# A loop of three turns with the others written out, and matmuls on zeros at both ends, in a pre-norm layer of attention and a ternary linear map

## The chip, the cores and the metric

The kernel runs on one core of one Trainium2 chip, in one launch. The metric is device time in microseconds (us): 209.9 is the median of two runs of the kernel before, which took 209.47 and 210.34. The reader meets five compute engines: TensorE (PE: matmuls and transposes; PEld are its weight loads), VectorE (DVE), ScalarE (ACT), GpSimd (POOL) and SyncE (SP), which here only issues DMAs.

## What is computed

The input x has 8 batches of 256 tokens with 256 channels, all fp32. Cut to what matters:

```python
h   = layernorm(x)                                  # no scale, no shift
qkv = h @ w_qkv + b_qkv                             # 256 -> 768; 16 heads of 16
q, k = q*cos + rotate_half(q)*sin, k*cos + rotate_half(k)*sin
s   = where(causal, q @ k.T / 4, -9e15)             # per head, 256 x 256
x   = x + softmax(s) @ v @ w_o + b_o
h   = layernorm(x)
x   = x + h @ (ternary(w_f) * mean|w_f|).T + b_f    # ternary: clip(round(w / mean), -1, 1)
```

Batches are independent of each other. The heads are small: 16 channels each, so one product of a head uses few rows of TensorE and eight of them are laid side by side.

## The kernel before, in words

**Order.** Nothing plans the work. For each engine the program lists its instructions in the order in which they are issued, and semaphores join the engines: an instruction that waits holds up all that stands behind it on its engine. `do(z, step)` issues a step for batch z where there is such a batch, and nothing otherwise; `pair` does so for two batches; `once` issues a step in one turn only. The Python loop over `turn` is written out when the program is built, so it leaves no loop on the chip. `wait(engine, semaphore, n)` issues a wait only where n is positive, and `engine.wait_ge` issues it always.

**Steps of a batch z**, in order of dependence. Layernorm: statistics (VectorE), deviation (GpSimd), normalise (ScalarE), `xn_transpose` (TensorE, four transposes), and a split of the result into a high and a low half (`xn_high` on ScalarE, `xn_low` on VectorE), so that each fp32 product is three matmuls: high by high, high by low, low by high. Projections: `qk_project(z, 0)` and `(z, 1)` for q and k, `v_project(z)`, each of twelve matmuls. In the trace, a matmul's name shows the moving operand first: `xn_h,w_h` belongs to q and k (L817 to L819), `w_h,xn_h` to v (L830 to L832). Rotation: products on VectorE, sums on GpSimd for q and on VectorE for k. SyncE spreads the rotated rows by DMA into `q_t` and `k_t`, of which there are three slots.

**Sessions.** Attention needs the row maximum before the exponential. So the scores of a batch are computed twice. First as scores (`mask` and `score`, tile `score_ps`, L839 and L848), of which VectorE only takes the negated maximum of each row (`maxima`, L639). Six such pieces make a batch. The maxima are transposed (`maxima_transpose`, L909), copied by ScalarE (`max_t_copy`, L447) and moved by a DMA (`move_maxima`) into a spare row of `q_t`. Then the scores are computed again, transposed and with the maximum as an extra row (`score_t`, L860, tile `scoret_ps`), so that the exponential on ScalarE (`exps`, L453) already gives what the product with v needs. `session(a, b, m)` issues piece m (0 to 5) of the scores of batch a together with piece m of the transposed scores of batch b = a - 1, woven into one another. The text calls it session (a,b,m); b is `-` where there is none. The even and odd pieces of a batch's scores alternate between two buffers only where the other kind of session is absent: for batch 0 the scores use `scoret_ps` as their second buffer, and for batch 7 the transposed scores use `score_ps`. Otherwise session m + 1 waits until VectorE has taken the maxima of session m.

**After the exponential** GpSimd clears what lies above the diagonal (`causal`). `values(b, g)`, g from 0 to 3, multiplies by v into `pv_ps` (L931), with a column of ones that gives the row sums; `o_copy` (ScalarE) takes two groups at a time; `o_transpose` (L944) transposes back; `normalise_attention` (VectorE) divides. Then `attn_transpose` (L953), a split into high and low, `attn_project` (L968 to L970), `residual`, the second layernorm, `xn2_transpose`, a split, `ternary_linear` (L982 and L983, eight matmuls), `output` on VectorE (L680) and `store` by DMA. `o_transpose(c)` waits until `output` of batch c - 1 is done. The last batch goes through the steps behind `o_transpose` in two halves of 128 tokens, which use the tile `a_ps`.

**Turns.** Turn t issues sessions (t-3,t-4,1) to (t-3,t-4,5), the projections of batches t-2 and t-1, values of batch t-4, the end of batch t-5, and at its end session (t-2,t-3,0) and `o_transpose(t-4)`. A turn is counted in this text from one session 0 to the next: turn 4 from (1,0,0) to (2,1,0), turn 8 from (5,4,0) to (6,5,0), turn 10 up to (8,7,0), where batch 8 doesn't exist. Turns 3 to 8 are a loop, and turns 9 to 11 are written out.

**Zeros.** `keep_warm(n)` issues n matmuls of 512 columns on a tile of zeros, whose results nobody reads. Before, there are 19, at the start: 14 before the first transpose and 5 before the first projection.

## Time and profile before

| | |
|---|---|
| median of the runs | 209.9 us |
| the profiled execution | 209.53 us, of which the span from first to last instruction is 207.8 |
| TensorE (PE) | 182.8 us busy, 88% |
| its weight loads (PEld) | 141.8 us, 68%, beside the matmuls |
| VectorE (DVE) | 150.7 us, 73% |
| ScalarE (ACT) | 102.6 us, 49% |
| GpSimd (POOL) | 93.6 us, 45% |
| mean granted TensorE clock | 0.983 of full speed |
| instructions | 6163 |
| DMA | 11.21 MB, mean 54 GB/s |

Times in the trace count from the start of the span. Busy time of TensorE overlaps itself: a matmul's record runs until it has drained, while the next one is issued already, so start times tell more than durations where matmuls follow each other. A row of a timeline may stand for several like instructions (x8); what stands in brackets at its end is how long the engine was idle ahead of it and which instruction released it.

### The profile page before, as it was taken

Reading aid. Unit: us, or ns where it says so; the run is one execution under the profiler, and the core shown is the slowest. Engines: PE = TensorE matmul, PEld = TensorE weight load, DVE = VectorE, ACT = ScalarE, POOL = GpSimd, SP = SyncE. Lnnn points to the kernel's source line nnn. Section 1 sums busy time; section 2 is a strip of 40 time slices with the busy share of each in tenths; the row PEclk is TensorE's granted clock in tenths of the full one; section 3 lists DMA queues with packets and bytes.
Section 4 is the critical chain, followed back from the end, with each engine's and each line's share of the span. In section 5 each row is a group of like instructions: output and inputs, shape, how many; then the busy total and the mean of one; then the engine's idle time right before and its main releaser. Section 6 shows DMA issues by size and latency. Waiting matters only on the chain.

```text
span 207.8 us, 6163 instructions
## 1 busy us (share of the span) xinstructions
PE 182.8 (88%) x2569; PEld 141.8 (68%) x2569; DVE 150.7 (73%) x285; ACT 102.6 (49%) x149; POOL 93.6 (45%) x159
## 2 busy tenths in 40 slices
PE   7679977779999999999999999999899898898634
PEld 2268855657787787778777877788677676675423
DVE  0488986679899959995999599939994867331443
ACT  2593211676345933583368335834364555466220
POOL 1713302353357625662567246704583347158170
PEclk9999999999999999999999999999999999999985
DMA  6993110001000310030102010201030000300101
GB/s 211 317 313 106 54 47 11 0 30 52 28 3 3 104 42 15 3 104 19 39 3 101 6 50 3 90 17 54 2 101 11 0 3 3 104 2 3 50 2 50
DMA packets 11148, 11.21 MB, mean 54 GB/s; under 512 B 1264, under 2 KB 10608, under 8 KB 11120
## 3 DMA queue, kind: packets, MB, share of 16 engines
q1 hardware_dynamic: 10832, 10.03, 14.6%
q10 hardware_dynamic: 288, 0.79, 1.1%
q8 instruction: 20, 0.33, 0.7%
q14 instruction: 8, 0.07, 0.1%
HBM read 4.39 MB, written 2.10 MB: 31 GB/s over the span
## 4 chain that ended last, share of the span: by engine, by line
PE 59%; DVE 20%; POOL 5%; issue 5%; ACT 4%; DMA 3%; SPq 2%; DVEq 0%; POOLq 0%; ACTq 0%
DVE neg_max L639 12%; PE pv_ps L931 10%; PE score_ps L848 10%; PE scoret_ps L860 7%; PE score_ps L839 4%; PE a_ps L830 3%; PE a_ps L817 3%; ACT probs L453 2%; DMA bias_v<-in_b_v 2%; POOL probs L333 2%; POOL x_bias L341 2%; PE c_ps L953 2%; DVE rope_c L623 2%; PE c_ps L982 2%; PE a_ps L819 2%
## 5 line engine op out<-in xcount | busy, mean ns | idle before, releaser
L453 ACT ACTIVATE probs<-scoret_ps 128x1024 f32<-128x1024 f32 x45 | 46.1, 1024 | 61.8 <-PE scoret_ps L860 61.8
L333 POOL TENSOR_SCALAR_AFFINE_SELECT probs<-probs 128x512 f32<-128x512 f32 (+1 forms) x48 | 38.7, 813 | 56.4 <-ACT probs L453 56.2
L639 DVE TENSOR_REDUCE neg_max<-score_ps 128x4 f32<-128x1024 f32 (+1 forms) x45 | 54.8, 1217 | 11.8 <-PE score_ps L848 11.0
L860 PE MATMUL scoret_ps<-q_t,k_t 32*128 32x256 f32 (+1 forms) x480 | 51.2, 341 | 0.0
L848 PE MATMUL score_ps<-k_t,q_t 31*128 31x128 f32 (+1 forms) x480 | 50.4, 337 | 0.0
L860 PEld LDWEIGHTS scoret_ps<-q_t,k_t 32*128 32x128 f32 x480 | 35.1, 185 | 0.3 <-DMA q_t<-max_t 0.2
L848 PEld LDWEIGHTS score_ps<-k_t,q_t 31*128 31x128 f32 x480 | 33.8, 186 | 0.1
L931 PE MATMUL pv_ps<-probs,v 128*32 128x128 f32 (+1 forms) x512 | 25.8, 330 | 0.2 <-ACT o_t L457 0.2
L839 PE MATMUL score_ps<-mask_bf,shift_bf 32*128 32x128 bf16 (+1 forms) x360 | 14.6, 199 | 9.3 <-DVE neg_max L639 7.9
L817 PE MATMUL a_ps<-xn_h,w_h 128*128 128x256 f32 x64 | 19.4, 303 | 1.8 <-DVE xn_l L609 1.8
L931 PEld LDWEIGHTS pv_ps<-probs,v 128*32 128x32 f32 x512 | 13.9, 109 | 10.1 <-issue 3.2
L839 PEld LDWEIGHTS score_ps<-mask_bf,shift_bf 32*128 32x128 bf16 x360 | 8.6, 92 | 17.9 <-DVE neg_max L639 14.0
L299 POOL TENSOR_SCALAR rstd<-mean_var 128x2 f32<-128x2 f32 (+1 forms) x17 | 3.3, 195 | 33.3 <-DVE mean_var L595 32.7
L819 PE MATMUL a_ps<-xn_l,w_h 128*128 128x256 f32 x64 | 18.0, 281 | 0.0
L818 PE MATMUL a_ps<-xn_h,w_l 128*128 128x256 f32 x64 | 18.0, 281 | 0.0
L349 POOL TENSOR_TENSOR x_bias<-x,linear_bias 128x512 f32<-128x512 f32 (+1 forms) x9 | 10.4, 1156 | 10.2 <-DVE x L663 10.2
L817 PEld LDWEIGHTS a_ps<-xn_h,w_h 128*128 128x128 f32 x64 | 12.0, 188 | 4.2 <-issue 3.2
L623 DVE SCALAR_TENSOR_TENSOR rope_c<-a_ps,bias_qk,const 128x256 f32<-128x256 f32 x32 | 13.9, 476 | 1.3 <-PE a_ps L819 1.2
L625 DVE SCALAR_TENSOR_TENSOR rope_s<-a_ps,bias_qk,const 128x256 f32<-128x256 f32 x32 | 13.9, 475 | 0.0
L680 DVE SCALAR_TENSOR_TENSOR xs<-c_ps,wf_scale,x_bias 128x512 f32<-128x512 f32 x7 | 5.3, 750 | 10.5 <-PE c_ps L983 10.5
L457 ACT COPY o_t<-pv_ps 128x512 f32<-128x512 f32 x16 | 9.3, 580 | 6.8 <-PE pv_ps L931 6.8
L818 PEld LDWEIGHTS a_ps<-xn_h,w_l 128*128 128x128 f32 x64 | 12.1, 189 | 0.0
(116 smaller groups left out, 375.4 us busy)
## 6 DMA issues: line engine op xcount, KB each, us to landing
xs<-in_L_attn_x SPq DMA_DIRECT2D x8, 256.0 KB, 6.3
q_t<-roped SPq DMA_DIRECT2D x16, 128.0 KB, 2.1
k_t<-roped SPq DMA_DIRECT2D x16, 128.0 KB, 2.1
out_y<-xs SPq DMA_DIRECT2D x7, 256.0 KB, 2.2
wqkv<-in_w_qkv ACTq DMA_DIRECT2D x2, 384.0 KB, 4.2
const<-in_consts SPq DMA_DIRECT2D x2, 256.0 KB, 5.0
wf<-in_w_f SPq DMA_DIRECT2D x1, 256.0 KB, 5.2
wo<-in_w_o SPq DMA_DIRECT2D x1, 256.0 KB, 5.5
```

What stands on the lines that cost most here:

```text
L333: nc.gpsimd.affine_select(out=blk, in_=blk, compare_op=ALU.is_ge, fill=0.0, base=0, pattern=[[0, blk.shape[1]], [1, P]], channel_multiplie ...
L453: nc.scalar.activation(probs[m // THIRDS][:, m % THIRDS], scoret_banks(b, m)[:], ACT.Exp).then_inc(exp_done, 1)
L623: nc.vector.scalar_tensor_tensor(rope_c[:, j, e], half[e], offset[e], cos_tab, ALU.add, ALU.mult)
L625: last = nc.vector.scalar_tensor_tensor(rope_s[:, j, e], half[1 - e], offset[1 - e], sin_tab, ALU.add, ALU.mult)
L639: nc.vector.tensor_reduce(neg_max[:, t, first:first + 2, heads.start:heads.stop], score_banks(a, m)[:].rearrange("p g (h k) -> p g h k", k ...
L817: mm(dst, w_h[:, c, cols], xn_h[:, c, :], start=c == 0, stop=False)
L818: mm(dst, w_l[:, c, cols], xn_h[:, c, :], start=False, stop=False)
L819: last = mm(dst, w_h[:, c, cols], xn_l[:, c, :], start=False, stop=c == C - 1)
L839: mm(score_banks(a, m)[:, gg].rearrange("p (h k) -> p h k", k=keys)[:, :, cols], shift_bf[rows, P - ROWS * (strip + 1):2 * P - ROWS * (str ...
L848: made = mm(score_banks(a, m)[:, gg, i * keys:(i + 1) * keys], q_t[a % SLOTS][rows, u, t * P:(t + 1) * P], k_t[a % SLOTS][rows, u, 0:keys] ...
L860: made = mm(scoret_banks(b, m)[:, gg, i * width:(i + 1) * width], k_t[b % SLOTS][rows, u, t * P:(t + 1) * P], q_t[b % SLOTS][rows, u, t * ...
L931: last = mm(pv_ps[VW * i:VW * (i + 1), base + t * P:base + S], v[b % SLOTS][:, t, 4 * g + i, :], src, start=t == 0, stop=t == 1)
```

## The change

It does four things. The loop runs over turns 5 to 7 instead of 3 to 8 on all engines, and the turns that left it are written out with their steps in another order. Matmuls on zeros are added: 28 instead of 19 ahead of the first projection, 13 more among the sessions of batch 0, 11 among the sessions (8,7,m), and 18 behind the last values product. They now write to tiles that are free at their place (`pv_ps`, `a_ps`, `scoret_ps`), behind a wait that holds for that. The order of turns 9 to 11 changes. And where a wait's number is always positive, the plainer `wait_ge` replaces `wait`, which issues the same.

The order of TensorE, and the new functions:

```diff
-            def keep_warm(n):
+            def keep_warm(dst, n):
                 for _ in range(n):
-                    mm(c_ps[:], zeros_bf[:, 0:P], zeros_bf[:], start=True, stop=True)
+                    mm(dst, zeros_bf[:, 0:P], zeros_bf[:], start=True, stop=True)
 
             def start_warm(n):
                 pe.wait_ge(zeros_made, 1)
-                keep_warm(n)
+                keep_warm(pv_ps[:], n)
+
+            def stay_warm(n):
+
+                pe.wait_ge(rope_mul, 2 * B)
+                keep_warm(a0_ps[:], n)
+
+            def end_warm(n):
+
+                pe.wait_ge(causal_done, SESSIONS * B)
+                keep_warm(scoret_ps[:, 0], n)
 
             def ternary_scale():
                 pe.wait_ge(wf_step, 1)
                 pe.wait_ge(ones_made, 1)
+                pe.wait_ge(attn_bias_made, 1)
                 mm(c_ps[:, D:D + 1], ones[:], wf_abs[:, 0:1], start=True, stop=True).then_inc(wf_sum_ps, 1)
...
-            start_warm(14)
+            start_warm(20)
             do(0, xn_transpose)
-            start_warm(5)
+            start_warm(8)
             do(0, qk_project, 0)
             do(0, qk_project, 1)
             do(0, v_project)
             do(1, xn_transpose)
             value_bias()
+            do(1, qk_project, 0)
+            do(1, qk_project, 1)
+            pair(0, -1, session, 0)
+            pair(0, -1, session, 1)
+            start_warm(2)
+            do(1, v_project)
+            pair(0, -1, session, 2)
+            start_warm(2)
+            pair(0, -1, session, 3)
+            start_warm(2)
+            do(2, xn_transpose)
+            pair(0, -1, session, 4)
+            start_warm(2)
+            pair(0, -1, session, 5)
+            do(2, qk_project, 0)
+            do(0, maxima_transpose)
+            do(2, qk_project, 1)
+            start_warm(5)
+            pair(1, 0, session, 0)
+            pair(1, 0, session, 1)
+            do(2, v_project)
+            pair(1, 0, session, 2)
+            pair(1, 0, session, 3)
+            do(3, xn_transpose)
+            do(0, values, 0)
+            pair(1, 0, session, 4)
+            do(3, qk_project, 0)
+            pair(1, 0, session, 5)
+            do(0, values, 1)
+            do(1, maxima_transpose)
+            do(0, values, 2)
             ternary_scale()
-            do(1, qk_project, 0)
-            pair(0, -1, session, 0)
-            for turn in range(3, 9):
+            do(0, values, 3)
+            pair(2, 1, session, 0)
+            do(0, o_transpose)
+            for turn in range(5, 8):
...
+            pair(5, 4, session, 1)
+            do(3, attn_transpose, 0)
+            do(6, qk_project, 1)
+            pair(5, 4, session, 2)
+            do(3, attn_project, 0)
+            pair(5, 4, session, 3)
+            do(6, v_project)
+            pair(5, 4, session, 4)
+            do(4, values, 0)
+            do(7, xn_transpose)
+            pair(5, 4, session, 5)
+            do(4, values, 1)
+            do(3, xn2_transpose, 0)
+            do(5, maxima_transpose)
+            do(4, values, 2)
+            do(4, values, 3)
+            do(3, ternary_linear, 0)
+            pair(6, 5, session, 0)
+            do(4, o_transpose)
             pair(6, 5, session, 1)
+            do(7, qk_project, 0)
+            pair(6, 5, session, 2)
             do(4, attn_transpose, 0)
             do(7, qk_project, 1)
-            pair(6, 5, session, 2)
+            pair(6, 5, session, 3)
             do(4, attn_project, 0)
-            pair(6, 5, session, 3)
+            pair(6, 5, session, 4)
             do(5, values, 0)
-            pair(6, 5, session, 4)
-            do(7, v_project)
+            do(5, values, 1)
             pair(6, 5, session, 5)
-            do(5, values, 1)
             do(4, xn2_transpose, 0)
             do(6, maxima_transpose)
             do(5, values, 2)
@@ -1041,38 +1215,50 @@
             do(5, attn_transpose, 0)
             pair(7, 6, session, 2)
             do(5, attn_project, 0)
+            do(6, values, 0)
             pair(7, 6, session, 3)
-            do(6, values, 0)
-            do(6, values, 1)
+            do(7, v_project)
             pair(7, 6, session, 4)
             do(5, xn2_transpose, 0)
+            do(6, values, 1)
             pair(7, 6, session, 5)
+            do(6, values, 2)
             do(5, ternary_linear, 0)
-            do(6, values, 2)
             do(7, maxima_transpose)
             do(6, values, 3)
             do(6, o_transpose)
+            stay_warm(3)
             pair(8, 7, session, 0)
+            stay_warm(2)
             do(6, attn_transpose, 0)
             pair(8, 7, session, 1)
+            stay_warm(2)
             pair(8, 7, session, 2)
+            stay_warm(2)
             do(6, attn_project, 0)
             pair(8, 7, session, 3)
+            stay_warm(2)
             pair(8, 7, session, 4)
-            pair(8, 7, session, 5)
             do(7, values, 0)
             do(7, values, 1)
+            pair(8, 7, session, 5)
             do(6, xn2_transpose, 0)
             do(7, values, 2)
+            do(7, values, 3)
+            end_warm(3)
             do(6, ternary_linear, 0)
-            do(7, values, 3)
             do(7, o_transpose)
             do(7, attn_transpose, 0)
             attn_transpose(7, 1)
+            end_warm(3)
             do(7, attn_project, 0)
+            end_warm(2)
             attn_project(7, 1)
+            end_warm(6)
             do(7, xn2_transpose, 0)
+            end_warm(2)
             xn2_transpose(7, 1)
+            end_warm(2)
             do(7, ternary_linear, 0)
             ternary_linear(7, 1)
```

ScalarE at the end, where the second half's normalisation now stands behind the first half's split, and `v_copy(7)` behind `max_t_copy(7)`:

```diff
             do(5, second_normalise, 0)
             do(6, exps, 4)
             do(5, xn2_high, 0)
+            do(6, o_copy, 0)
             do(6, exps, 5)
             do(7, max_t_copy)
+            do(7, v_copy)
...
+            do(7, o_copy, 0)
             do(6, second_normalise, 0)
-            do(7, o_copy, 0)
+            do(7, exps, 5)
             do(6, xn2_high, 0)
-            do(7, exps, 5)
             do(7, o_copy, 1)
             do(7, attn_high, 0)
             attn_high(7, 1)
             do(7, second_normalise, 0)
+            do(7, xn2_high, 0)
             second_normalise(7, 1)
-            do(7, xn2_high, 0)
```

VectorE in turn 9, where both rotary products of batch 7 now stand between the maxima:

```diff
+            do(6, maxima, 0)
+            do(4, normalise_attention, 0)
+            do(4, normalise_attention, 1)
+            do(6, maxima, 1)
+            do(7, rope_products, 0)
+            do(6, maxima, 2)
+            do(4, attn_low, 0)
+            do(7, rope_products, 1)
+            do(6, maxima, 3)
+            do(4, residual, 0)
```

On GpSimd and SyncE the written out turns carry the same steps. GpSimd fills its constants ahead of the first deviation, and adds the bias of batches 3 to 7 a step or two elsewhere between the masks.

**How the rows move.** First TensorE from session (0,-,2) on, that is its queue among the first sessions, where nothing but scores of batch 0 and projections stands. `mask_bf` rows are the masks of a session and `k_t,q_t` rows its scores; `const,xn` is the transpose of a batch's normalised input. Before:

```order
L839 MATMUL score_ps<-mask_bf,shift_bf 128x2x32 x8
L848 MATMUL score_ps<-k_t,q_t 128x256 x4
L839 MATMUL scoret_ps<-mask_bf,shift_bf 128x4x32 x8
L848 MATMUL scoret_ps<-k_t,q_t 128x128 x8
L839 MATMUL score_ps<-mask_bf,shift_bf 128x2x32 x8
L848 MATMUL score_ps<-k_t,q_t 128x256 x4
L830 MATMUL a_ps<-w_h,xn_h 128x256
```

and now:

```order
L962 MATMUL score_ps<-mask_bf,shift_bf 128x2x32 x8
L971 MATMUL score_ps<-k_t,q_t 128x256 x4
L894 MATMUL pv_ps<-zeros_bf 128x512 x2
L962 MATMUL scoret_ps<-mask_bf,shift_bf 128x4x32 x8
L971 MATMUL scoret_ps<-k_t,q_t 128x128 x8
L894 MATMUL pv_ps<-zeros_bf 128x512 x2
L888 MATMUL a_ps<-const,xn 128x128 x4
L962 MATMUL score_ps<-mask_bf,shift_bf 128x2x32 x8
L971 MATMUL score_ps<-k_t,q_t 128x256 x4
L894 MATMUL pv_ps<-zeros_bf 128x512 x2
L962 MATMUL scoret_ps<-mask_bf,shift_bf 128x2x32 x8
L971 MATMUL scoret_ps<-k_t,q_t 128x256 x4
```

Sessions 2 and 3, neighbours before, now have two zeros between them, and so have 3, 4 and 5; the value projection that stood behind session 4 is gone from there, since it now stands ahead of session 2.

Then TensorE at the start of turn 11, after the output transpose of batch 6 (`const,o_t`), where the sessions hold only transposed scores of batch 7 (`q_t,k_t`). Before:

```order
L944 MATMUL c_ps<-const,o_t 128x128 x4
L944 MATMUL pv_ps<-const,o_t 128x128 x4
L860 MATMUL scoret_ps<-q_t,k_t 128x256 x4
L953 MATMUL c_ps<-const,attn 128x128 x4
L860 MATMUL score_ps<-q_t,k_t 128x128 x8
L860 MATMUL scoret_ps<-q_t,k_t 128x256 x4
L968 MATMUL c_ps<-wo_h,attn_h 128x256
```

and now:

```order
L1067 MATMUL c_ps<-const,o_t 128x128 x4
L1067 MATMUL pv_ps<-const,o_t 128x128 x4
L894 MATMUL a_ps<-zeros_bf 128x512 x3
L983 MATMUL scoret_ps<-q_t,k_t 128x256 x4
L894 MATMUL a_ps<-zeros_bf 128x512 x2
L1076 MATMUL c_ps<-const,attn 128x128 x4
L983 MATMUL score_ps<-q_t,k_t 128x128 x8
L894 MATMUL a_ps<-zeros_bf 128x512 x2
L983 MATMUL scoret_ps<-q_t,k_t 128x256 x4
L894 MATMUL a_ps<-zeros_bf 128x512 x2
L1091 MATMUL c_ps<-wo_h,attn_h 128x256
```

No step has moved here; nine zeros stand between the steps.

Last TensorE at the end of turn 11: `probs,v` rows are the last values products, `wf_t` rows the linear layer of batch 6. Before:

```order
L931 MATMUL pv_ps<-probs,v 32x128 x4
L982 MATMUL c_ps<-wf_t,xn_h 128x256
...
L983 MATMUL c_ps<-wf_t,xn_l 128x256
L931 MATMUL pv_ps<-probs,v 32x256 x4
L931 MATMUL pv_ps<-probs,v 32x128 x4
L944 MATMUL c_ps<-const,o_t 128x128 x4
```

and now:

```order
L1054 MATMUL pv_ps<-probs,v 32x256 x4
L1054 MATMUL pv_ps<-probs,v 32x128 x4
L894 MATMUL scoret_ps<-zeros_bf 128x512 x3
L1105 MATMUL c_ps<-wf_t,xn_h 128x256
...
L1106 MATMUL c_ps<-wf_t,xn_l 128x256
L1067 MATMUL c_ps<-const,o_t 128x128 x4
```

The linear layer of batch 6 has moved behind the last values product, with three zeros ahead of it, and so stands right ahead of the last output transpose.

## Rows read from the trace of the kernel before

**Rows 1.** Windows: stretch, its length, busy time (instructions) by engine, PEclk, DMA share, GB/s.

```profile
61.00:82.00 21.00, 20.56 (x322) 16.59 (x318) 18.02 (x34) 11.54 (x17) 11.15 (x19) 1.00 0.12 41
...
145.00:165.00 20.00, 18.07 (x310) 13.93 (x304) 16.13 (x28) 10.06 (x14) 11.27 (x15) 1.00 0.09 30
165.00:180.00 15.00, 13.37 (x207) 9.63 (x202) 9.21 (x16) 7.13 (x11) 6.82 (x11) 1.00 0.12 38
...
190.00:200.00 10.00, 6.30 (x60) 4.36 (x52) 5.24 (x13) 2.21 (x4) 3.83 (x8) 1.00 0.08 26
200.00:207.80 7.80, 3.31 (x12) 2.31 (x12) 2.01 (x6) 1.83 (x4) 1.83 (x6) 0.56 0.10 35
```

**Rows 2.** Timeline of TensorE, head: start, duration, line, instruction, [idle before <-releaser].

```profile
8.69 0.63 PE L776 MATMUL a_ps<-const,xn 128*128 128x128 f32 x4 [1.67 <-ACT xn L423]
9.16 1.24 PE L782 MATMUL c_ps<-zeros_bf 128*128 128x512 bf16 x5
11.55 0.36 PE L817 MATMUL a_ps<-xn_h,w_h 128*128 128x256 f32 x1 [1.16 <-DVE xn_l L609]
```

**Rows 3.** Operation on tile `zeros_bf`: ns min/median/max, first and last start, form.

```profile
L782 PE MATMUL c_ps<-zeros_bf x19: 379/634/634, 1.4 to 10.0; 128*128 128x512 bf16 x19
```

**Rows 4.** Timeline of TensorE, first sessions.

```profile
21.45 0.28 PE L839 MATMUL scoret_ps<-mask_bf,shift_bf 32*128 32x64 bf16 x8
...
22.60 0.38 PE L817 MATMUL a_ps<-xn_h,w_h 128*128 128x256 f32 x1
...
24.22 0.29 PE L839 MATMUL score_ps<-mask_bf,shift_bf 32*128 32x64 bf16 x8
...
25.09 0.61 PE L848 MATMUL scoret_ps<-k_t,q_t 31*128 31x128 f32 x8
27.17 0.29 PE L839 MATMUL score_ps<-mask_bf,shift_bf 32*128 32x64 bf16 x8 [1.47 <-DVE neg_max L639]
...
32.50 0.39 PE L909 MATMUL scoret_ps<-const,neg_max 128*16 128x128 f32 x2 [0.75 <-DVE neg_max L639]
```

**Rows 5.** Chain of waits in order of time: start, duration, what.

```profile
33.31 1.93 DMA q_t<-max_t
```

**Rows 6.** Timeline of TensorE and VectorE, sessions (1,0,0), (1,0,1) and (2,1,0).

```profile
35.38 0.23 PE L839 MATMUL score_ps<-mask_bf,shift_bf 32*128 32x128 bf16 x2 [0.54 <-DMA q_t<-max_t]
...
36.76 1.23 DVE L639 TENSOR_REDUCE neg_max<-score_ps 128x8 f32<-128x1024 f32 x1 [2.18 <-PE score_ps L848]
...
38.04 0.20 PE L839 MATMUL score_ps<-mask_bf,shift_bf 32*128 32x64 bf16 x2 [1.32 <-DVE neg_max L639]
...
54.46 0.23 PE L839 MATMUL score_ps<-mask_bf,shift_bf 32*128 32x128 bf16 x2
```

**Rows 7.** Timeline of ScalarE and TensorE before session (6,5,0).

```profile
135.65 0.36 ACT L447 COPY max_t<-scoret_ps 16x256 f32<-16x256 f32 x1
...
138.88 0.23 PE L839 MATMUL score_ps<-mask_bf,shift_bf 32*128 32x128 bf16 x2
```

**Rows 8.** Timeline of TensorE and VectorE, turn 11 to the last output transpose.

```profile
178.65 1.13 PE L860 MATMUL scoret_ps<-q_t,k_t 32*128 32x256 f32 x8
...
190.74 0.39 PE L982 MATMUL c_ps<-wf_t,xn_h 128*128 128x256 f32 x1 [0.34 <-DVE xn_l L673]
...
191.89 0.86 PE L931 MATMUL pv_ps<-probs,v 128*32 128x256 f32 x16
...
192.00 0.75 DVE L680 SCALAR_TENSOR_TENSOR xs<-c_ps,wf_scale,x_bias 128x512 f32<-128x512 f32 x1 [1.31 <-PE c_ps L983]
...
193.50 0.63 PE L944 MATMUL c_ps<-const,o_t 128*128 128x128 f32 x4 [0.75 <-ACT o_t L457]
```

**Rows 9.** Timeline of TensorE after the last output transpose.

```profile
195.56 0.44 PE L953 MATMUL a_ps<-const,attn 128*128 128x128 f32 x2 [0.19 <-DVE attn L649]
...
202.31 0.69 PE L953 MATMUL a_ps<-const,xn 128*128 128x128 f32 x2 [1.12 <-ACT xn L423]
...
203.02 0.58 PE L982 MATMUL a_ps<-wf_t,xn_h 128*128 128x256 f32 x1
...
204.72 0.41 PE L983 MATMUL a_ps<-wf_t,xn_l 128*128 128x256 f32 x1
```

More of the change, by code:

```diff
@@ L443, in max_t_copy @@
             def max_t_copy(b):
[L444 removed]
+                act.wait_ge(maxt_ps, b + 1)
                 if b > 0:
@@ L670, in xn2_low @@
             def xn2_low(c, part):
-                wait(dve, xn2h_made, c + part + 1)
+                dve.wait_ge(xn2h_made, c + part + 1)
                 wait(dve, ffn_ps, c)
@@ L732, in _ @@
                 do(turn, xn_low)
-                once(turn == 3, ternary_weights)
                 do(turn - 4, xn2_low, 0)
+            do(3, output, 0)
+            do(6, maxima, 0)
[8 more added lines that the diff above has]
+            do(4, residual, 0)
+            do(4, second_statistics, 0)
+            do(6, maxima, 4)
+            do(7, rope_sum, 1)
+            do(6, maxima, 5)
+            do(4, xn2_low, 0)
             do(4, output, 0)
```

246 lines of the change are left out of this document (170 added, 76 removed).

## The prediction, made before the changed kernel ran

> **What bounds the kernel now.** I read the windows table first, by stage, then the timeline of TensorE with its waits, then VectorE and ScalarE where those waits end. A middle turn keeps TensorE busy 20.56 of 21.0 us [rows 1]: nothing is to be had there, and the change leaves turns 5 to 7 as they were. What can move lies at the two ends. Between 21 and 35 us TensorE waits 1.47 us for a row maximum and 0.75 us for the last one [rows 4]; from 145 to 165 us it is idle 1.93 us, from 165 to 180 us 1.63 us [rows 1]; and after 200 us its mean granted clock is 0.56 of 2.4 GHz, so most of that stretch ran at 1.2 GHz [rows 1]. Over the whole kernel's middle the granted clock is 1.00, so zeros have no clock to win back before 200 us.
>
> A second bound runs through every attention session: TensorE and VectorE alternate on one score buffer. Session (1,0,0) begins at 35.38, its maximum begins at 36.76 and takes 1.23, and session 1 begins at 38.04 [rows 6]: 2.66 us a session, six of them 16.0. After the last maximum a transpose, a copy on ScalarE and a DMA of 1.93 us [rows 5] lead to the next batch's session 0: from 32.50 to 35.38 that is 2.88 [rows 4, 6]. So no turn can be shorter than about 16.0 + 2.9 = 18.8 us, however little TensorE has to do.
>
> **The change, part by part.** All durations are of the profiled execution, 209.53 us (span 207.8 and 1.7 around it); the median of the runs shown is 209.9. A measurement of this kernel tells a difference of about 2% from none: below 205.7 is faster, above 214.1 slower.
>
> *Head, at nothing.* Six more zeros stand before the first transpose, in front of which TensorE waits 1.67 us; three more before the first projection, which waits 1.16 [rows 2]. A zero costs, at full clock, (1.24 - 0.38) / 4 = 0.22 us, from five of them in 1.24 [rows 2] with 0.38 for the last to drain [rows 3]. Six are 1.3, three 0.65: both fit. Without that cover they would cost 1.9. The clock there is not better for them, since the first projection already runs at 0.12 us a matmul (twelve in 1.62, [rows 4]). Loops and the plainer form of wait are written out when the program is built and issue nothing.
>
> *A, start to session (1,0,0).* Counted from session (0,-,1) at 21.45, which the change puts one projection (1.62, from 22.60 to 24.22, [rows 4]) later, while that projection then is no longer behind it. Ahead of the transpose of the maxima TensorE's queue gains four pairs of zeros, 8 x 0.22 = 1.75; the projection (2,0), 1.62; and sessions 2 and 3 drawn apart. Side by side these two took 24.22 to 25.70, 1.48; one alone takes 22.60 - 21.45 = 1.15 [rows 4], so apart they cost 2.30, 0.82 more. Sum 4.2. Against that stand the waits of 1.47 and 0.75 that the queue absorbs: 2.0 remains. Behind it, projection (2,1) (1.62) and five zeros (1.1) with the transpose itself lie under the 2.88 us of copy and DMA, 0.1 over at most. The low end is that the zeros fall into waits that I don't see: 2.0 - 1.75 = +0.2. I take +1.9, near the sum of rows; ends +0.2 and +2.0.
> In the timeline the matmuls of session 3 (25.09) start among those of session 2, and both are through by 25.70 [rows 4]. The Trainium skill, "TensorE: Matmul & The Clock Gate" (Part 3: Packing small matmuls), has weight loads overlap running matmuls only where the row groups differ; sessions 2 and 3 use different halves of the rows, a zero uses all. By that rule, which the two rows bear out, the 0.82 is lost as soon as a zero stands between; without it A would be 1.1 and the time 211.9.
>
> *B, turns 4 to 7.* The projections that moved forward leave turn 4, but turn 4 took 19.08 (35.38 to 54.46, [rows 6]) against the alternation's 18.8: 0.2 to win, and another 0.2 in turn 5, whose order is old but whose VectorE finds one rotary product done already. -0.4; ends -0.6 and 0.
>
> *C, turn 8.* Projection (7,0), 1.62, leaves it. The next session 0 starts at 138.88, right behind TensorE's work, but its maxima are copied only at 135.65, right behind another copy of ScalarE [rows 7]; copy and DMA (0.36 + 1.93, and 0.1 of handing over) let it start at 138.0. So 0.9 of the 1.62 comes back. Ends -1.6 and -0.5 (the maxima themselves half a microsecond later).
>
> *D, turn 9.* It gets projection (7,0) and gives up the value projection of batch 7, the same twelve matmuls: 0. The queue could now close the waits (at best 1.1 of the stretch's 1.93, [rows 1]) or, with both rotary products of batch 7 between the maxima on VectorE, grow by 0.6.
>
> *E, turn 10.* It gets the value projection, 1.6, against 1.63 of waits [rows 1]; two of the three places where work now stands are not where those waits were, so I take +0.5. Three zeros (0.65) then stand behind the output transpose, and session (8,7,0) follows there now without a wait [rows 8]: they are on the path, +0.6. Together +1.1; ends -0.2 (moved work fills waits, and 0.4 of the zeros lies under the DMA) and +1.6.
>
> *F, turn 11.* Eight zeros among the last sessions, 1.75; TensorE waits hardly there. The linear layer of batch 6 goes behind the last values product. That brings the product forward by 190.74 to 191.89, 1.15, and the wait of 0.34 in front: -1.5. But the last output transpose waits for batch 6's output on VectorE, which wants that layer: before, 193.50 - 191.89 = 1.61 from the product's start; now product 0.86, three zeros 0.65, layer 1.15, output 0.75 and 0.05 of handing over [rows 8], 3.46, which is 1.85 more. 1.75 - 1.5 + 1.85 = +2.1, which I take. Low end +0.4, where the eight zeros lie in waits; high end +3.6, where the product can't come forward because its exponential and mask on ScalarE and GpSimd don't.
>
> *G, after the last output transpose.* Fifteen zeros hold TensorE busy between short steps. At 1.2 GHz two transposes took 0.69, at 2.4 GHz 0.44; the eight matmuls of the last layer 203.02 to 204.72 for seven steps, 0.24 each, against 1.15 / 8 = 0.14 in turn 11 [rows 8, 9]. On the path lie one pair of transposes (0.25) and four matmuls (0.4): -0.65. Batch 7's first half no longer waits on ScalarE for the second's normalisation, -0.2; three zeros ahead of the projection come 0.2 too long. -0.6; ends -1.0 and +0.3 (clock stays down and zeros then take twice as long).
> Before, the clock fell while TensorE waited more than it worked: 3.31 busy of 7.8 us after 200 [rows 1]. The same page of the Trainium skill (Part 1) calls the low clock the default, which activity lifts; by that the zeros would do it, by the start of this trace, where zeros alone first ran at half speed and then at full (0.634 against 0.38, [rows 3]), too.
>
> Sum: 1.9 - 0.4 - 0.9 + 0 + 1.1 + 2.1 - 0.6 = **+3.2**, 209.5 + 3.2 = **212.7 us**. All low ends give -3.9 (205.6), all high ends +7.6 (217.1).
>
> **Rivals.**
> R1, slower: the alternation bounds turns 8 to 10 as well, and the projections that were put there don't fall into its gaps but into the stretch between a maximum and the next session. Then C, D and E stand at -0.5, +0.6 and +1.6: +4.7, 214.2. For it: turn 8's next session hangs on a copy, not on TensorE [rows 7]. Against it: idle time of 1.93 and 1.63 in just these turns [rows 1]. It decides if session (8,7,0), 180.35 by my sum, starts later than 181.7.
> R2, the zeros cost nothing: at every place TensorE waits at least as long, because ScalarE or VectorE comes later in the new order. A +0.2, E +0.5, F +0.4: -0.8, 208.7. For it: five zeros fit the DMA wait of A well. Against it: in the rows of before, TensorE doesn't wait among the last sessions, nor at sessions 0 and 1.
> R3: the zeros are too little and the clock falls at the end as before, G at +0.3: 213.6. For it: it fell although TensorE still had work in each step. Against it: zeros lifted it at the start.
> That the change does nothing is out: TensorE issues 51 more matmuls.
>
> **How the numbers follow.** Forecast 0.47, R1 0.32, R2 0.15, R3 0.06. The forecast, R3 and most of R2 lie within 2%: same 0.63. Slower: most of R1 and the upper edge of the forecast, 0.32. Faster needs all low ends at once, the lower edge of R2: 0.05. The range, 207.3 to 216.0, reaches over R2 and past R1 towards F's high end; the all-low and all-high sums stay outside.
>
> **What would show it.** Transposed maxima of batch 0 at 34.4 instead of 32.50; session (1,0,0) at 37.3, (2,1,0) at 56.0 instead of 54.46; turns 5 to 7 at 21.1 each; session (6,5,0) at 139.5; (8,7,0) at 180.35; the last output transpose at 197.3 instead of 193.50; a granted clock near 1.00 after 200 us and 1.2 us, not 2.1, for the last layer. A wait in front of the zeros at sessions 2 to 5, or among the last sessions, would prove A or F wrong; a clock below 1.00 in the middle, everything.

## The result and the profile after

The changed kernel takes 214.05 us (median of 11 runs, 213.92 to 214.4). Against the kernel before, run beside it on the same chip, the ratio is 1.0141, 95% interval 1.011 to 1.0172: slower by 1.1 to 1.7%, which is within the 2% that the prediction called no change. The forecast was 212.7 against 209.9, a ratio of 1.013, with a range up to 216.0.

The two kernels differ in spread as well. The kernel before took 209.47 to 216.77 in ten executions beside it, the changed one 0.5 us from end to end. The comparison leaves out executions that lie more than 1.5% above the kernel's best; the others of before average 214.05 / 1.0141 = 211.1, and the profiled one of 209.53 is among the quickest. So the two profiled executions (spans 207.8 and 212.6) stand 4.8 us apart, and the kernels as measured 3.0. Both numbers need an explanation.

The windows table of the changed kernel, same columns as [rows 1]:

```profile
61.00:82.00 21.00, 20.50 (x320) 16.59 (x319) 16.59 (x30) 11.44 (x18) 11.29 (x18) 1.00 0.12 41
...
145.00:165.00 20.00, 18.46 (x299) 14.30 (x298) 15.46 (x29) 9.30 (x13) 9.76 (x14) 1.00 0.13 43
165.00:180.00 15.00, 13.59 (x218) 10.38 (x219) 9.29 (x13) 8.43 (x13) 7.81 (x11) 1.00 0.01 3
...
190.00:200.00 10.00, 8.25 (x109) 5.49 (x105) 1.82 (x4) 4.75 (x8) 4.87 (x9) 1.00 0.03 11
200.00:207.80 7.80, 5.83 (x31) 3.27 (x31) 4.05 (x12) 2.32 (x5) 3.70 (x10) 1.00 0.08 24
207.80:212.60 4.80, 2.08 (x12) 1.52 (x12) 1.39 (x3) 0.37 (x1) 0.01 (x1) 1.00 0.16 55
```

The middle turn is the same to 0.06 us. The granted clock is 1.00 to the end, where it was 0.56. After 190 us TensorE is busy for 16.2 of 22.6 us, where before it was 9.6 of 17.8.

Where the 4.8 us came in is read from start times. The timeline of TensorE from session (0,-,2) to (2,1,0), to hold against [rows 4] and [rows 6]:

```profile
26.20 0.29 PE L962 MATMUL score_ps<-mask_bf,shift_bf 32*128 32x64 bf16 x8
...
27.37 0.60 PE L894 MATMUL pv_ps<-zeros_bf 128*128 128x512 bf16 x2
27.90 0.40 PE L962 MATMUL scoret_ps<-mask_bf,shift_bf 32*128 32x128 bf16 x8
...
34.54 0.38 PE L1032 MATMUL scoret_ps<-const,neg_max 128*16 128x128 f32 x2
...
37.44 0.23 PE L962 MATMUL score_ps<-mask_bf,shift_bf 32*128 32x128 bf16 x2
...
53.53 0.39 PE L1032 MATMUL scoret_ps<-const,neg_max 128*16 128x128 f32 x2 [0.54 <-DVE neg_max L707]
...
56.46 0.23 PE L962 MATMUL score_ps<-mask_bf,shift_bf 32*128 32x128 bf16 x2 [0.65 <-DMA q_t<-max_t]
```

Sessions 2 and 3 start at 26.20 and 27.90, with zeros at 27.37 between them; in [rows 4] their matmuls are woven. No row up to 34.54 has a wait (a bracket at its end): TensorE's queue sets the time. Against before, the transposed maxima are 2.04 later, session (1,0,0) 2.06, session (2,1,0) 2.00. The last two rows have waits for a maximum and for the DMA of the maxima.

ScalarE's copy of the maxima and session (6,5,0), as in [rows 7]:

```profile
137.54 0.36 ACT L478 COPY max_t<-scoret_ps 16x256 f32<-16x256 f32 x1
...
140.04 0.23 PE L962 MATMUL score_ps<-mask_bf,shift_bf 32*128 32x128 bf16 x2
```

From copy to session it is 2.50, where the prediction had 2.39 for copy and DMA. The session's row has no wait, so TensorE's own steps behind the maxima end at that time too. The lag against before has shrunk to 1.16 us.

The transpose of batch 6 (`const,xn`) in turn 11, before:

```profile
188.68 0.66 PE L953 MATMUL c_ps<-const,xn 128*128 128x128 f32 x4
```

Turn 11 of the changed kernel, on TensorE, then two rows of ScalarE and one of VectorE, to hold against that row and [rows 8]:

```profile
181.25 1.13 PE L983 MATMUL scoret_ps<-q_t,k_t 32*128 32x256 f32 x8
...
193.81 0.66 PE L1076 MATMUL c_ps<-const,xn 128*128 128x128 f32 x4 [0.63 <-ACT xn L454]
...
195.42 0.86 PE L1054 MATMUL pv_ps<-probs,v 128*32 128x256 f32 x16 [0.17 <-POOL probs L343]
...
196.68 0.47 PE L1105 MATMUL c_ps<-wf_t,xn_h 128*128 128x256 f32 x1
...
198.92 0.63 PE L1067 MATMUL c_ps<-const,o_t 128*128 128x128 f32 x4 [0.94 <-DVE xs L748]
...
192.18 0.58 ACT L488 COPY o_t<-pv_ps 128x512 f32<-128x512 f32 x1 [0.43 <-PE pv_ps L1054]
192.66 1.09 ACT L454 ACTIVATE xn<-x,rstd 128x256 f32<-128x256 f32 x2
...
198.02 0.75 DVE L748 SCALAR_TENSOR_TENSOR xs<-c_ps,wf_scale,x_bias 128x512 f32<-128x512 f32 x1 [2.16 <-PE c_ps L1106]
```

Session (8,7,0) is 2.60 late and the last output transpose 5.42, so most is lost between them. The transpose of batch 6 (193.81) has a wait of 0.63 that wasn't there before: it wants ScalarE's normalisation (192.66), which stands behind the copy of batch 7's first values (192.18), and that waits for TensorE. The last values product starts at 195.42, the layer of batch 6 at 196.68, its output at 198.02, and the last output transpose waits 0.94 for that output.

The end, to hold against [rows 9]:

```profile
207.81 0.44 PE L1076 MATMUL a_ps<-const,xn 128*128 128x128 f32 x2 [0.75 <-ACT xn L454]
...
208.33 0.47 PE L1105 MATMUL a_ps<-wf_t,xn_h 128*128 128x256 f32 x1
208.64 0.28 PE L1106 MATMUL a_ps<-wf_t,xn_l 128*128 128x256 f32 x1
208.76 0.29 PE L1105 MATMUL a_ps<-wf_t,xn_h 128*128 128x256 f32 x1
208.88 0.28 PE L1106 MATMUL a_ps<-wf_t,xn_l 128*128 128x256 f32 x1
209.18 0.39 PE L1105 MATMUL a_ps<-wf_t,xn_h 128*128 128x256 f32 x1
...
209.63 0.28 PE L1106 MATMUL a_ps<-wf_t,xn_l 128*128 128x256 f32 x1
```

The last layer takes 208.33 to 209.91 where it was 203.02 to 205.13: once they run, its matmuls start 0.12 apart (208.64, 208.76, 208.88), and the fifth comes at 209.18, when VectorE's split of the second half is through. From the last output transpose to the end of the span it is 13.68 instead of 14.30.

| from | to | before | after | difference | forecast |
|---|---|---|---|---|---|
| start | first projection | 11.55 | 11.79 | +0.24 | 0 |
| first projection | session (1,0,0) | 23.83 | 25.65 | +1.82 | A +1.9 |
| (1,0,0) | (5,4,0), turns 4 to 7 | 82.40 | 82.35 | -0.05 | B -0.4 |
| (5,4,0) | (6,5,0), turn 8 | 21.10 | 20.25 | -0.85 | C -0.9 |
| (6,5,0) | (7,6,0), turn 9 | 20.15 | 20.36 | +0.21 | D 0 |
| (7,6,0) | (8,7,0), turn 10 | 19.62 | 20.85 | +1.23 | E +1.1 |
| (8,7,0) | last output transpose | 14.85 | 17.67 | +2.82 | F +2.1 |
| last output transpose | end of span | 14.30 | 13.68 | -0.62 | G -0.6 |
| | | | | +4.8 | +3.2 |

### The profile page after: what moved, and what is told of

It is laid out like the page before. It is cut to its first block, busy times and chain, and to the rows that moved or that the text cites. A ratio compares the mean times of both kernels' runs of the same rounds, so it can differ in the third digit from the quotient of the medians.

```text
span 212.6 us, 6265 instructions
## 1 busy us (share of the span) xinstructions
PE 193.6 (91%) x2620; PEld 146.0 (69%) x2620; DVE 151.0 (71%) x285; ACT 102.7 (48%) x149; POOL 93.4 (44%) x159
## 4 chain that ended last, share of the span: by engine, by line
PE 60%; DVE 16%; POOL 7%; issue 6%; ACT 4%; DMA 3%; SPq 2%; DVEq 0%; POOLq 0%; ACTq 0%
PE score_ps L971 10%; DVE neg_max L707 8%; PE pv_ps L1054 7%; PE scoret_ps L983 6%; PE score_ps L962 4%; PE a_ps L940 4%; PE a_ps L942 3%; PE a_ps L941 3%; POOL probs L343 3%; DMA bias_v<-in_b_v 3%; ACT probs L484 2%; POOL x_bias L351 2%; PE a_ps L953 2%; PE c_ps L1076 2%; PE c_ps L1105 2%
## 5 line engine op out<-in xcount | busy, mean ns | idle before, releaser
L343 POOL TENSOR_SCALAR_AFFINE_SELECT probs<-probs 128x512 f32<-128x512 f32 (+1 forms) x48 | 38.2, 805 | 68.2 <-ACT probs L484 68.2
L894 PE MATMUL pv_ps<-zeros_bf 128*128 128x512 bf16 x41 | 12.6, 454 | 1.4 <-POOL zeros_bf L304 1.4
L336 POOL TENSOR_TENSOR roped<-rope_c,rope_s 128x256 f32<-128x256 f32 x8 | 5.9, 732 | 17.0 <-DVE rope_s L693 17.0
```

Of the source, the lines that this page charges most:

```text
L343: nc.gpsimd.affine_select(out=blk, in_=blk, compare_op=ALU.is_ge, fill=0.0, base=0, pattern=[[0, blk.shape[1]], [1, P]], channel_multiplie ...
```

## The experiments

They ran in three series. The quickest execution of the kernel before was 209.39, 209.25 and 209.66 us in these and 209.47 beside the changed kernel, so a difference of 0.3 us to the changed kernel's 214.05 counts only where a trace shows it too.

**The kernel before once more.** No edit.

> The kernel before, unchanged, to see why its executions spread from 209.5 to 213 us while those of the changed kernel stay within 0.5. Theory 1, the clock: the executions differ by how long TensorE's granted clock is low. Then spans and clocks go together: 0.983 at 207.8 us of span, and about 0.01 lower for each further microsecond, since in the profiled execution 7 us at the low level at the end cost under 1 us and only work that sets the end can lose time. Rival, the transfers: the first loads land at different times. Then the clock is 0.983 in slow and quick executions alike and the spread is there in every kernel with this start.

Measured: ratio 1.0014 (0.9974 to 1.0054). Among the 27 compared executions of the kernel before in this series, span and clock go together on the whole: 207.7 at 0.982 and 0.983, 208.3 to 209.4 at 0.973 to 0.976, 209.8 to 210.0 at 0.965 to 0.967, 210.0 and 210.1 at 0.959. From end to end that is some 0.01 of clock per microsecond, as the first theory has it. It is not the whole: six executions have 208.4 to 208.7 at 0.980 and 0.981, 0.7 to 1.0 above the best at nearly the best clock, and no trace of one of them is there. The profiled execution here has a span of 209.4 and shows where the rest lies. A window, and then the timeline of TensorE in it:

```profile
28.00:32.00 4.00, 4.00 (x28) 3.37 (x26) 2.36 (x4) 0.59 (x1) 0.00 (x0) 0.57 0.19 66
```

```profile
27.16 0.29 PE L839 MATMUL score_ps<-mask_bf,shift_bf 32*128 32x64 bf16 x8 [1.47 <-DVE neg_max L639]
...
28.32 0.49 PE L830 MATMUL a_ps<-w_h,xn_h 128*128 128x256 f32 x1
28.61 0.42 PE L831 MATMUL a_ps<-w_l,xn_h 128*128 128x256 f32 x1
...
30.75 0.41 PE L832 MATMUL a_ps<-w_h,xn_l 128*128 128x256 f32 x1
...
34.01 0.39 PE L909 MATMUL scoret_ps<-const,neg_max 128*16 128x128 f32 x2 [0.74 <-DVE neg_max L639]
```

Session (0,-,4) at 27.16 has the same wait of 1.47 us as in [rows 4]. The value projection of batch 1 behind it starts its matmuls 0.21 apart instead of 0.12: the clock is at its low level, and the maxima come at 34.01 instead of 32.50. So the execution on which the prediction was worked out lacked a fall of the clock that this one has and that cost about 1.5 us; mean clocks of 0.976 and below in others suggest that they have one too. The Trainium skill, "TensorE: Matmul & The Clock Gate" (Part 1: The HAM clock gate), says that how many matmuls run slow at the start of one and the same kernel varies from run to run. The rows here show two runs that differ in this way in the middle of a kernel.

**The order without the added zeros.** All `stay_warm` and `end_warm` lines and the five `start_warm` among the first sessions out; head as before:

```diff
-            start_warm(20)
+            start_warm(14)
...
-            start_warm(8)
+            start_warm(5)
```

> The changed kernel without its 51 added zeros (19 at the start as before). Theory 1 (each zero on the path costs 0.22 us, and the new order alone is worth little): against the profiled 212.6 us of span, 1.75 less among the first sessions, 0.65 ahead of session (8,7,0), 1.75 among the last sessions, 0.5 ahead of the linear layer, and 0.6 more at the end, where the clock falls again: 208.5 of span, and executions that spread by some 3 us as before, median near that of before or 0.5 above. Rival (the zeros lie in waits, the order costs the time): 212 or more.

Measured: 209.63 median, spans from 207.0, ratio 0.9925 (0.9885 to 0.9965). The first theory is right that the order is not the cost, and still too high: the new order by itself is faster than the old one, by 0.75%, and the quickest spans are 207.0 against 207.7.

```profile
32.10 0.39 PE L1032 MATMUL scoret_ps<-const,neg_max 128*16 128x128 f32 x2
...
35.01 0.23 PE L962 MATMUL score_ps<-mask_bf,shift_bf 32*128 32x128 bf16 x2 [1.10 <-DMA q_t<-max_t]
```

The maxima come at 32.10 and session (1,0,0) at 35.01, 0.4 ahead of before. The clock falls here too, somewhat later:

```profile
36.00:40.00 4.00, 2.68 (x42) 2.08 (x38) 2.90 (x6) 1.84 (x3) 0.65 (x1) 0.73 0.00 0
```

From session (1,0,0) to (1,0,3) this execution takes 9.59 us (35.01 to 44.60). The same order at clock 1.00, in the run without zeros among the first sessions below, takes 8.03 (35.02 to 43.05), so the fall cost some 1.5 us again.

**Only the zeros of the end.** In the kernel before:

```diff
+            end_warm(3)
             do(7, attn_project, 0)
+            end_warm(2)
             attn_project(7, 1)
+            end_warm(6)
             do(7, xn2_transpose, 0)
+            end_warm(2)
             xn2_transpose(7, 1)
+            end_warm(2)
```

> The kernel before with the fifteen zeros behind the last output transpose and nothing else. Theory 1 (the end is where the clock is lost): clock 1.00 in every execution, 207.2 us of span, 208.9 in all, executions within 0.5 us of each other, ratio to before about 0.99. Rival (the clock also falls elsewhere in other executions, and the zeros among the first and last sessions prevent that): the profiled one gains 0.6, but the spread of 2 to 3 us stays, with clocks below 1.00.

Measured: ratio 0.9956 (0.9928 to 0.9985). Five of twelve executions are as the first theory has it, 207.0 to 207.2 us of span at clock 1.00, 0.6 under the best of before. The other six compared run from 209.58 to 210.33 at clocks of 0.984 to 0.992, as the rival says: the end is mended, the first sessions are not. The profiled execution is one of these, with a span of 208.6:

```profile
28.00:32.00 4.00, 4.00 (x28) 3.32 (x26) 2.37 (x4) 0.59 (x1) 0.00 (x0) 0.60 0.22 70
```

Its clock was low in the head as well: the five zeros ahead of the first projection took 2.34 us where they took 1.24 in [rows 2]. That cost nothing, since the first projection came at 11.41 all the same (before 11.55). So a fall of the clock counts by where it falls, and the mean clock alone does not give the time.

**All but the zeros of the end.** The six `end_warm` lines out of the changed kernel.

> The changed kernel without the 18 zeros behind the last values product; those at the start and among the last sessions stay. Theory 1: 0.5 less ahead of the linear layer, 0.6 more at the end at the low clock, so 212.7 of span, 214.4 in all; the executions spread again by 2 us or more, their clock near 0.98. Rival (the zeros at the start keep the clock for good): spread under 0.5 us and the clock at 1.00.

Measured: 214.39 (213.92 to 214.78), ratio 1.0138 (1.008 to 1.0196). The time is as expected, the spread is 0.9 and not 2: the zeros ahead of the end do keep the clock up to there, and neither theory had the middle course. Two windows:

```profile
190.00:200.00 10.00, 7.83 (x102) 5.09 (x98) 2.65 (x6) 4.60 (x8) 4.64 (x8) 1.00 0.08 27
200.00:212.00 12.00, 6.51 (x26) 4.79 (x26) 4.61 (x13) 2.67 (x6) 3.71 (x10) 0.61 0.06 18
```

The clock is 1.00 up to 200 us and falls behind it.

**Without the zeros among the first sessions.**

```diff
-            start_warm(2)
             do(1, v_project)
             pair(0, -1, session, 2)
-            start_warm(2)
             pair(0, -1, session, 3)
-            start_warm(2)
             do(2, xn_transpose)
             pair(0, -1, session, 4)
-            start_warm(2)
             pair(0, -1, session, 5)
...
-            start_warm(5)
```

> The changed kernel without the 13 zeros among the sessions of batch 0; the 28 of the head, the 11 among sessions (8,7,m) and the 18 at the end stay. Theory (the zeros there are on the path, but they keep the clock): the transposed maxima of batch 0 about 2.1 us earlier than in the changed kernel (34.54), the best executions at 210.4 us of span, 212.1 in all, and a spread again of 1 to 3 us with clocks below 1.00, since in the kernels without these zeros the clock falls at 28 to 42 us in some executions. Rival (head and end zeros are enough for the clock): all executions within 0.5 us of 212.1, clock 1.00.

Measured: ratio 1.0081 (1.0043 to 1.0119), 211.54 to 213.58 over the ten executions compared, three of them above 213 at a clock of 0.992, the others at 0.998 to 1.00. As expected: these zeros cost 2.1 us in a good execution (from the first projection to the maxima 20.64, 11.48 to 32.12, instead of 22.75), and without them some executions lose the clock.

**Without the zeros around sessions (8,7,m).** The five `stay_warm` lines out.

> The changed kernel without the 11 zeros around the sessions (8,7,m). Theory (TensorE has no wait there, each costs its 0.22 us): 2.4 less, 210.2 us of span, 211.9 in all, clock 1.00 and executions within 0.5 us, since TensorE is busy there without them. Rival (they fill waits on ScalarE): 212 or more of span.

Measured: 211.15 median (210.97 to 211.97), ratio 1.0024 (0.9991 to 1.0057), clock 0.998 to 1.00 in all ten executions. That is 2.9 less than the changed kernel, 0.26 a zero. The timeline of TensorE:

```profile
180.26 1.13 PE L983 MATMUL scoret_ps<-q_t,k_t 32*128 32x256 f32 x8
...
195.73 0.63 PE L1067 MATMUL c_ps<-const,o_t 128*128 128x128 f32 x4 [0.94 <-DVE xs L748]
```

From session (8,7,0) to the last output transpose it is 15.47 instead of 17.67, and the session follows the output transpose of batch 6 (179.26) at 1.00 instead of 1.64. The clock doesn't need these zeros.

**The zeros ahead of session 2.**

```diff
+            start_warm(2)
             pair(0, -1, session, 2)
-            start_warm(2)
             pair(0, -1, session, 3)
```

> The changed kernel with the two zeros between sessions (0,-,2) and (0,-,3) put ahead of session 2, so that these two follow each other again. Theory (sessions on different halves of the rows overlap, and a zero between them takes that away): 0.8 to 0.95 less, 211.7 us of span, 213.4 in all. Rival (only the number of zeros counts): 212.5 of span, no change within 0.2.

Measured: 213.09 (212.92 to 213.15), 0.96 less than the changed kernel, with as many zeros. On TensorE:

```profile
26.26 0.29 PE L962 MATMUL score_ps<-mask_bf,shift_bf 32*128 32x64 bf16 x8
...
27.13 0.61 PE L971 MATMUL scoret_ps<-k_t,q_t 31*128 31x128 f32 x8
...
33.21 0.38 PE L1032 MATMUL scoret_ps<-const,neg_max 128*16 128x128 f32 x2
```

Session 2 starts at 26.26 and the last matmuls of session 3 at 27.13: woven again. So the loss of overlap that the prediction had put at 0.82 is shown: in the changed kernel session 2 takes 1.17 (26.20 to 27.37) and session 3 1.28 (27.90 to 29.18), together 0.97 more than the 1.48 that they take woven [rows 4]. The Trainium skill, "TensorE: Matmul & The Clock Gate" (Part 3: Packing small matmuls), has weight loads overlap running matmuls only where the row groups differ. These rows agree, as sessions 2 and 3 use different halves of the rows and a zero uses all.

**The normalisation first.** On ScalarE:

```diff
+            do(6, second_normalise, 0)
             do(7, o_copy, 0)
-            do(6, second_normalise, 0)
             do(7, exps, 5)
```

> The changed kernel with the second normalisation of batch 6 ahead of the copy of batch 7's first values on ScalarE, as before the change. Theory (that copy waits for TensorE's values, and the transpose of batch 6 waits 0.63 us behind it): the wait ahead of that transpose goes, the last output transpose 0.6 earlier than 198.92, 212.0 of span, 213.6 in all. Rival (GpSimd's mask, not ScalarE, is late next): 0.2 less at most.

Measured: 213.5 (213.4 to 213.5), 0.55 less; in the trace, from session (8,7,0) at 180.88 to the last output transpose, it is 17.24 instead of 17.67. On TensorE:

```profile
192.74 0.66 PE L1076 MATMUL c_ps<-const,xn 128*128 128x128 f32 x4
...
194.63 0.86 PE L1054 MATMUL pv_ps<-probs,v 128*32 128x256 f32 x16 [0.45 <-POOL probs L343]
...
198.12 0.63 PE L1067 MATMUL c_ps<-const,o_t 128*128 128x128 f32 x4 [0.94 <-DVE xs L748]
```

The transpose of batch 6 waits no longer; a part of the gain goes again as a wait for GpSimd's mask, 0.45 instead of 0.17.

**The linear layer first.**

```diff
+            do(6, ternary_linear, 0)
             do(7, values, 3)
             end_warm(3)
-            do(6, ternary_linear, 0)
             do(7, o_transpose)
```

> The changed kernel with the linear layer of batch 6 ahead of the last values product again, and its three zeros behind that product, under the copy that the last output transpose waits for. The prediction's terms for the move were +1.85 and -1.5, and 0.65 for the zeros, so by them 1.0 less: 211.6 of span. Rival (the layer has to wait for VectorE's split where it stood before, and the move is worth nothing by itself): 0.3 less, 212.3 of span, 213.7 in all.

Measured: 213.74 (213.65 to 213.89), 0.31 less, as the rival has it; from session (8,7,0) at 181.09 to the last output transpose it is 17.41 instead of 17.67. On TensorE:

```profile
193.65 0.66 PE L1076 MATMUL c_ps<-const,xn 128*128 128x128 f32 x4 [0.63 <-ACT xn L454]
...
195.76 0.38 PE L1105 MATMUL c_ps<-wf_t,xn_h 128*128 128x256 f32 x1 [0.67 <-DVE xn_l L741]
...
198.50 0.63 PE L1067 MATMUL c_ps<-const,o_t 128*128 128x128 f32 x4
```

The layer now waits 0.67 for VectorE's split, a time in which the changed kernel computes the last values product. Two orders with different waits come out nearly alike.

**Zeros only under waits.** In the kernel before, besides the zeros of the end and 20 and 6 in the head:

```diff
+                once(turn == 3, start_warm, 5)
                 pair(turn - 3, turn - 4, session, 4)
...
+                once(turn == 3, start_warm, 2)
                 do(turn - 3, maxima_transpose)
...
+                once(turn == 4, start_warm, 5)
                 pair(turn - 3, turn - 4, session, 1)
...
+                once(turn == 4, start_warm, 5)
                 pair(turn - 3, turn - 4, session, 3)
```

> The order of the kernel before, with zeros only where TensorE waited in its trace: 20 and 6 in the head, 5 ahead of session (0,-,4), 2 ahead of the transposed maxima of batch 0, 5 each ahead of sessions (1,0,1) and (1,0,3), and the fifteen behind the last output transpose. Theory (zeros under waits cost nothing and keep the clock): every execution as the best one of the kernel with end zeros alone, 207.2 us of span, 208.9 in all, clock 1.00, spread under 0.5 us, ratio to before 0.990 against its undisturbed executions. Rival (a few zeros are not enough, or they lengthen the waits): clocks below 1.00 and 209.6 or more in half of the executions.

Measured: 208.92 (208.79 to 209.0), clock 0.999 to 1.00, ratio 0.9911 (0.9878 to 0.9944). As expected to 0.02 us. On TensorE:

```profile
25.80 1.03 PE L787 MATMUL pv_ps<-zeros_bf 128*128 128x512 bf16 x4 [0.16 <-issue]
27.12 0.29 PE L845 MATMUL score_ps<-mask_bf,shift_bf 32*128 32x64 bf16 x8 [0.29 <-DVE neg_max L639]
...
32.45 0.39 PE L915 MATMUL scoret_ps<-const,neg_max 128*16 128x128 f32 x2 [0.31 <-DVE neg_max L639]
```

The five zeros at 25.80 (the row has four of them) fill most of the wait of 1.47 [rows 4]; session 4 then starts at 27.12, before it was 27.17, and the maxima come at 32.45 against 32.50.

**The biases later.** On VectorE, in the same kernel:

```diff
-            bias_columns()
-            scale_bias()
             do(0, xn_low)
             low_weights(1)
             low_weights(2)
+            scale_bias()
+            bias_columns()
```

> The same, with VectorE's two steps on the biases behind the split of the first layernorm and of the weights. In the traces that split waits for the small load of the value bias, which lands at 10.3 to 10.6 us, while ScalarE's half was there at 9.9. Theory: the first projection starts 0.7 earlier, at 10.8, and so does everything: 206.5 us of span, 208.2 in all. Rival (the weights' low halves or the rotation's bias are late next): 0.2 less at most.

Measured: 208.17 (208.01 to 208.4), ratio 0.9877 (0.9843 to 0.991), as expected. VectorE's split starts at 10.11, released by ScalarE and no longer by the load:

```profile
10.11 0.69 DVE L609 TENSOR_TENSOR xn_l<-a_ps,xn_h 128x512 fp32r<-128x512 f32 x1 [1.47 <-ACT xn_h L435]
```

**The new order with zeros under waits.** The last two edits, `normalise_first`, no zeros among the sessions of batches 0 and (8,7,m) nor ahead of the linear layer, 4 ahead of (1,0,0), 5 each ahead of (1,0,1) and (1,0,3), and on GpSimd `add_bias(7)` behind the last mask.

> The changed order with zeros only where its trace shows waits: 20 and 6 in the head, none among the sessions of batch 0, 4 ahead of session (1,0,0), 5 each ahead of (1,0,1) and (1,0,3), none around the sessions (8,7,m) and ahead of the linear layer of batch 6, the fifteen at the end; the biases later, the second normalisation of batch 6 first, and GpSimd's bias of batch 7 behind the last mask. Theory (the order alone is 0.7 better than before where the clock is the same, 207.0 against 207.7; 0.6 for the end, 0.6 for the wait on ScalarE, 0.7 for the bias): 205.2 us of span, 206.9 in all, clock 1.00, ratio to before 0.98. Rival (without zeros among the first sessions the clock falls there in some executions): a spread of 1 us or more from 206.9 upwards.

Measured: 207.54 (207.32 to 207.81), clock 0.998 to 1.00, ratio 0.9847 (0.9809 to 0.9885): by its interval faster than the kernel before, by 1.5%, and the clock stays up. It is 0.6 over the expected 206.9; a wait of about that length, for the mask on GpSimd ahead of the last values product, stands in its trace, and no run takes it out:

```profile
189.22 0.86 PE L1054 MATMUL pv_ps<-probs,v 128*32 128x256 f32 x16 [0.65 <-POOL probs L343]
```

## Why the prediction held, and where its steps did not

The sign, the range and the size of the ratio held. The sum against the profiled execution did not quite: +4.8 came where +3.2 was forecast. That the ratio fits so closely is luck: a second error, on the clock, went the other way by about as much.

**Head, 0; measured +0.24.** Right that the nine zeros fit under the waits. In seven further kernels with the changed order the first projection started at 11.41 to 11.66; the 11.79 of the profiled execution goes with the load of the value bias, which VectorE had at 10.62 there and at 10.38 before. What had been missed is that this wait can be taken out, for 0.75 us. That the clock is no better for these zeros held for the profiled execution only; the run with the end's zeros alone shows the low clock in this place, at no cost.

**A, +1.9; measured +1.82.** The size is right, its parts nearly. The moved projection falls into the waits, as the sum had it: without the zeros session (1,0,0) comes 23.54 after the first projection, before it was 23.83. That is a gain of 0.3, where the sum leaves 0.6 (1.62 against waits of 2.22), since in that run VectorE works nearly without a wait up to 32.06, where its last maximum of batch 0 ends, and the transposed maxima come at 32.12. The zeros then cost 2.11, with the loss of the overlap between sessions 2 and 3, where 1.75 + 0.82 was forecast. The loss was put too low, at 0.82 for 0.96, and the zeros themselves too high, at 1.75 for some 1.15.

**B, -0.4; measured -0.05.** Failed. The floor of a turn was put at 18.8; the rows after show 56.46 - 37.44 = 19.02, with six sessions to the maxima in 16.09 and 2.93 from there to the next session, and waits at both places. The turn was at its floor already, and turn 5 took 21.09 where it had taken 21.12.

**C, -0.9; measured -0.85.** Right in size: the session now follows the copy as closely as copy and DMA allow. That TensorE's own queue ends there as well was not foreseen, and no run separates the two.

**D, 0; measured +0.21.** Within the bounds that the text gave (-1.1 to +0.6).

**E, +1.1; measured +1.23.** Right in both parts: the output transpose of batch 6 comes 0.58 later in its turn (0.5 was taken), and the three zeros behind it cost 0.65.

**F, +2.1; measured +2.82.** Up to the end of the sessions and the first values products 1.83 came in; 1.75 was forecast for the zeros, and the run without them says 2.2, against which 0.37 went that the new order saves, most of it a wait of 0.29 for an exponential. The last values product came forward by 1.60 after the transpose of batch 6 (1.5 forecast), and from there to the last output transpose it is 3.50 (3.46 forecast). The step that is missing is the 0.7 between: the normalisation of batch 6 was moved behind a copy that waits for TensorE. The prediction gave that edit no term; it bounded F by the exponential and the mask, and didn't ask what else on ScalarE is queued behind that copy.

**G, -0.6; measured -0.62.** Right in size and cause: the clock stays up, and without the end's zeros it falls (in the same order, from the last output transpose to the end, 14.38 us in the order alone and 15.04 without the end's zeros, instead of 13.68). The last layer took 1.58 and not 1.2, because half of it waits for VectorE.

**"Zeros have no clock to win back before 200 us."** Failed. It was read from one execution. In another of the same kernel the clock falls at 28 to 32 us, which costs 1.5 us, and with the zeros among the first sessions all twelve executions of the changed kernel have clocks of 0.998 to 1.00. This is why the measured difference is 3.0 and not 4.8: the compared executions of before lie on average 1.6 above the profiled one (211.1 against 209.53), and 1.6 is also what the sum had left out (4.8 against 3.2). How much of the former comes from the first sessions no run splits off in full; without its 13 zeros there the changed kernel averages 0.8 above its best execution (212.35 against 211.54).

Of the rivals, R1 had its point of decision at 181.7 for session (8,7,0), which came at 181.25; C, D and E together are +0.59, where the forecast had +0.2 and R1 +1.7. R2, zeros that cost nothing, is refuted by the kernels without them, and R3 by the clock. The 0.9 by which (8,7,0) missed its 180.35 is the late load, B, D and E (0.24 + 0.35 + 0.21 + 0.13, less 0.03 for A and C).

What stays open: why some executions keep the clock through the wait of 1.47 us and others don't isn't shown by any row, nor what sets executions at a clock of 0.98 and a span of 208.4 to 208.7 apart from the best.

## What to carry to other kernels

Matmuls on zeros pay where TensorE waits anyway and cost their full length, and more, where it does not: 51 of them spread over the kernel took the new order from -0.75% to +1.4% against the kernel before, while 39 put only under waits that the trace had shown brought the old order to -0.9%. Before a step is moved on an engine, look at what the step ahead of it waits for: a normalisation that was put behind a copy cost some 0.5 us here. Take the clock from several executions: a single profile can be the one that kept it.

## What the runs showed of the hardware

The same kernel ran at mean granted clocks from 0.983 down to 0.959, with nothing changed, and a fall of the clock followed a single wait of 1.47 us of TensorE in one execution and not in another. With zeros in the waits all six executions lay within 0.21 us, at clocks of 0.999 and 1.00. Two zeros between two sessions on different halves of the rows cost 0.96 us more than the same two ahead of them: woven, the sessions took 1.48 us, with zeros between them 1.17 and 1.28.
